# Causal masks of the score maxima moved to TensorE, with RWKV inputs mixed before the projection and q's rope products on two row halves

## The diff under test

Pieces that reach the diagonal were masked and reduced by one VectorE instruction, with a read of the accumulator after it. Now PE adds the mask to the bank with a bfloat16 product of the identity and the mask, and VectorE does a plain reduction. Where the diagonal piece is at most 256 keys wide, two heads share a bank and a reduction. Pieces are ordered by head pair, and are 160 instead of 192. How far pieces run ahead of the steps is now counted in stages (1.5, then 0.75), and in the opening fewer pieces are inserted.

RWKV: the projections used two weight sets, scaled by mix and 1 - mix, on the own and the former column. Now ScalarE writes the former column scaled, VectorE adds the own one times mix, and each projection is one product. The weights of q's latent and rope products are doubled, so that raw products use rows 0 to 63 and swapped ones rows 64 to 127; the latent of k and v has the rows of its half. The placer takes the free bank whose reader was placed longest ago, before it was the one used longest ago.

```diff
-PIECES = [(s, h, i, k) for s, (c, g) in enumerate(STAGES) for h in range(HG)
-          for i in range(QB * c, QB * (c + 1)) for k in range(i // HB + 1)]
+def pieces_of(s):
+    c, g = STAGES[s]
+    out = []
+    for pair in range(0, HG, 2):
+        for i in range(QB * c, QB * (c + 1)):
+            out += [(s, i, k, (h,)) for k in range(i // HB) for h in (pair, pair + 1)]
+            heads = [(pair, pair + 1)] if i % HB < HB // 2 else [(pair,), (pair + 1,)]
+            out += [(s, i, i // HB, hs) for hs in heads]
+    return out
...
-LEAD = 12
+LEAD, LATE_LEAD = 1.5, 0.75
+LATE_FROM = 6
...
-        if t >= FIRST_PIECES:
+        if t >= FIRST_PIECES and t % 2 == 0:
             pieces_to(done + 1)
...
-            oldest = sorted(open_, key=lambda b: last_use[b])
+            oldest = sorted(open_, key=lambda b: (read_at[reader_of(holds[b])] if holds[b] is not None and is_free(b) else last_use[b]))
...
             def rope_rows(kind, u):
-                w, src = (w_qrope, qkvT[k][Q0:P, :]) if x_ == 0 else (w_krope, xT[k])
+                w, src = (w_qrope, qT[k]) if x_ == 0 else (w_krope, xT[k])
+                half = slice(0, P) if x_ == 1 else slice(0, Q0) if kind == "raw" else slice(Q0, P)
...
-                give(nc.tensor.matmul(ps[:, :], w[:, start:start + P], src, start=True, stop=True), kind, u)
+                give(nc.tensor.matmul(ps[:, :], w[half, start:start + P], src[half, :], start=True, stop=True), kind, u)
...
             def piece(n):        # PE
-                wide = max(width, 2 * P)
-                nc.tensor.matmul(a_ps[n % A_RING][:, 0:wide], q_stack[i // HB][0:FLAG_ROW + 1, HG * g + h, i % HB * P:(i % HB + 1) * P],
-                                 k_stack[kh][0:FLAG_ROW + 1, HG * g + h, 0:wide],
-                                 start=True, stop=True).then_inc(a_full, 1)
+                own = kh == i // HB
+                width = (i + 1) * P - kh * H if own else H
+                for k, h in enumerate(heads):
+                    cols = slice(k * Q, (k + 1) * Q) if len(heads) == 2 else slice(0, width)
+                    ins = nc.tensor.matmul(a_ps[n % A_RING][:, cols], q_stack[i // HB][0:FLAG_ROW + 1, HG * g + h, i % HB * P:(i % HB + 1) * P],
+                                           k_stack[kh][0:FLAG_ROW + 1, HG * g + h, 0:cols.stop - cols.start],
+                                           start=(k == 0 or not own), stop=not own)
+                if own:
+                    blocks = a_ps[n % A_RING][:, 0:len(heads) * Q] if len(heads) == 2 else a_ps[n % A_RING][:, 0:width]
+                    blocks = blocks.rearrange("p (h k) -> p h k", h=len(heads))[:, :, width - P:width]
+                    ins = nc.tensor.matmul(blocks, ident_b[:], future_bits[:].unsqueeze(1).broadcast_to([P, len(heads), P]),
+                                           start=False, stop=True)
+                ins.then_inc(a_full, 1)
...
             def kvr(u, name, n):
-                nc.tensor.matmul(ps[:, 0:W], w_own[:, cols], xw[u][:, 1:1 + W], start=True, stop=False)
-                give(nc.tensor.matmul(ps[:, 0:W], w_former[:, cols], xw[u][:, 0:W], start=False, stop=True), name, u)
+                give(nc.tensor.matmul(ps[:, 0:W], w_kvr[n], xw[u][:, 1:1 + W], start=True, stop=True), name, u)
...
             def turn(name):      # ScalarE, RWKV
-                    freed(nc.scalar.activation(xw[u][:, 1:1 + W], ps[:, 0:W], ACT.Copy), "turn", name)
+                        nc.scalar.activation(xw[u][:, 1:2], xw[u][:, 0:1], ACT.Copy, scale=unmix[:, 0:1])
+                    ins = nc.scalar.activation(xw[u][:, 2:1 + W], ps[:, 0:W - 1], ACT.Copy, scale=unmix[:, 0:1])
...
             def piece(n):        # VectorE
-                if kh == i // HB:
-                    ins = nc.vector.tensor_tensor_reduce(ps, ps, future_strip[:, H - width:H], 1.0, NEVER, ALU.add,
-                                                         ALU.max, accum_out=dst)
-                else:
-                    ins = nc.vector.tensor_reduce(dst, ps, AX.X, ALU.max)
-                ins.then_inc(max_done, 1)
+                src = ps[:, :].rearrange("p (h k) -> p h k", h=2)[:, :, 0:width] if len(heads) == 2 else ps[:, 0:width]
+                nc.vector.tensor_reduce(mx[:, kh, at:at + len(heads)], src, AX.X, ALU.max).then_inc(max_done, 1)
...
+            def mix(name):       # VectorE, new
+                u = int(name[-1])
+                W = widths[u]
+                dve.wait_ge(edge_moved, u + 1)
+                ps = full(dve, "turn", name)
+                freed(nc.vector.scalar_tensor_tensor(xw[u][:, 1:1 + W], ps[:, 0:W], mix_col, xw[u][:, 1:1 + W],
+                                                     ALU.mult, ALU.add), "turn", name)
```

More of the change, by code:

```diff
@@ L60 @@
 FIRST_STEP = [STEPS.index((s, 0, 0)) for s in range(NSTAGE)] + [NSTEP]
-PIECES = [(s, h, i, k) for s, (c, g) in enumerate(STAGES) for h in range(HG)
-          for i in range(QB * c, QB * (c + 1)) for k in range(i // HB + 1)]
+def pieces_of(s):
[7 more added lines that the diff above has]
+    return out
+PIECES = [piece for s in range(NSTAGE) for piece in pieces_of(s)]
 NPIECE = len(PIECES)
@@ L70 @@
 RW = P + P // 2
-EARLY = dict(w_kv=KVR, w_q=QR, w_dec=P, w_vdec=P, w_qrope=G * RW, w_krope=G * RW, w_o=C)
+EARLY = dict(w_kv=KVR, w_q=2 * QR, w_dec=P, w_vdec=P, w_qrope=G * RW, w_krope=G * RW, w_o=C)
 CONST = dict(ident=P, future_t=P, low_mask=1, flag=1, g=1)
@@ L225, in make_order @@
     put(n - 2, ("rates",))
-    put(n, ("ternary_load",), ("mix_weights",))
+    put(n, ("ternary_load",), ("unmix",))
     put(n + 6, ("ternary",))
@@ L241, in make_order @@
         s = STEPS[n][0]
[L242 to L245, removed]
+        ahead = s + (n - FIRST_STEP[s]) / (FIRST_STEP[s + 1] - FIRST_STEP[s]) + (LEAD if s < LATE_FROM else LATE_LEAD)
+        k = min(int(ahead), NSTAGE - 1)
+        more = PIECE_END[k + 1] - PIECE_END[k] if k + 1 < NSTAGE else 0
+        pieces_to(min(PIECE_END[k] + int(more * (ahead - k)), done + 3))
         order.extend(at[n])
@@ L258, in make_order @@
     order += [("gelu_table",)] + straight(ffn(2, 1)[:2]) + [("mlp", 2, 1), ("ffn_out", 2, 1), ("mlp", 1, 2), ("ffn_add", 2, 1)]
-    order += straight(rwkv(2)[:4]) + [("rr", 2), ("tanh", 2), ("ffn_out", 1, 2), *straight(rwkv(2)[4:5]), ("ratio", 2), ("ffn_add", 1, 2),
+    order += straight(rwkv(2)[:5]) + [("rr", 2), ("tanh", 2), ("ffn_out", 1, 2), *straight(rwkv(2)[5:6]), ("ratio", 2), ("ffn_add", 1, 2),
                                       ("store", 1)]
-    order += [("gelu_table", 2)] + straight(rwkv(2)[7:] + ffn(2, 2)) + [("store", 2)]
+    order += [("gelu_table", 2)] + straight(rwkv(2)[8:] + ffn(2, 2)) + [("store", 2)]
     spread = []
@@ L281, with reader_of @@
     ffn_out="ffn_add", rk="clamp", rv="kv_mul", rr="tanh", rwkv_out="rwkv_add")
+def reader_of(job):
+    kind, *at = job
+    if kind == "turn" and at[0].startswith("rwkv"):
+        return ("mix", *at)
+    return (READ_BY[kind], *at)
 def place(jobs):
@@ L291, in place @@
     last_use = [-1] * NSHARED
-    order, emitted = [], set()
+    order, emitted, read_at = [], set(), {}
     def emit(job):
@@ L306, in emit @@
                 kind, *at = holds[bank]
-                reader = (READ_BY[kind], *at)
+                reader = reader_of(holds[bank])
                 if kind == "content":
@@ L324, in emit @@
             open_ = range(NSHARED)
+        read_at[job] = len(order)
         order.append(job)
@@ L383, in build_program @@
         future_rows = sb("future_rows", [P, P], BF16)
-        future_strip = sb("future_strip", [P, H])
+        future_cols = sb("future_cols", [P, P])
+        future_bits = sb("future_bits", [P, P], BF16)
         w_kv, w_q = w_early[:, EARLY_AT["w_kv"]], w_early[:, EARLY_AT["w_q"]]
         w_qdec = w_early[Q0:P, EARLY_AT["w_dec"]]
-        w_kdec = w_early[0:KVR, EARLY_AT["w_dec"]]
-        w_vdec = w_early[0:KVR, EARLY_AT["w_vdec"]]
+        w_kdec, w_vdec = w_early[:, EARLY_AT["w_dec"]], w_early[:, EARLY_AT["w_vdec"]]
         g_col = consts[0:KVR, CONST_AT["g"]]
-        w_qrope = w_early[Q0:P, EARLY_AT["w_qrope"]]
+        w_qrope = w_early[:, EARLY_AT["w_qrope"]]
         w_krope = w_early[:, EARLY_AT["w_krope"]]
@@ L401, in build_program @@
         half_neg = sb("half_neg", [P, HB])
+        (kvT_pair,) = under(("kvT_pair", 2 * KVR, H))
         oT, heads, headsT = (sb(n, [P, Q])[:] for n in ("oT", "heads", "headsT"))
         heads = heads.rearrange("p (i c) -> p i c", i=QB)
-        qkvT = [sb(f"qkvT{k}", [P, H])[:] for k in range(2)]
+        qT = [sb(f"qT{k}", [P, H])[:] for k in range(2)]
+        kvT = [kvT_pair[k * KVR:(k + 1) * KVR, :] for k in range(2)]
         probs = sb("probs", [P, P_RING, 2 * Q])
@@ L437, in build_program @@
         mix_col = w_late[:, LATE_AT["mix"]]
-        w_out = w_late[:, LATE_AT["wo"]]
+        w_kvr, w_out = [w_late[:, LATE_AT[name]] for name in ("wk", "wv", "wr")], w_late[:, LATE_AT["wo"]]
         small = sb("small", [P, 6])
```

(68 more changed lines are left out.)

17 lines of the change are left out of this document (5 added, 12 removed).

## The program it belongs to

```
x = x + attention(layernorm(x))     # 16 heads of 8 content and 32 rope dimensions, causal
x = x + ffn(layernorm(x))
x = x + rwkv(layernorm(x))
x = x + ffn(layernorm(x))

kv_c = rmsnorm(x @ W_kv) * g_kv;  q_c = x @ W_q            # ranks 32 and 64
q = concat(q_c @ W_qdec, rope(q_c @ W_qrope));  k = concat(kv_c @ W_kdec, rope(x @ W_krope))
scores = where(causal, (q . k) * scale, -inf);  out = softmax(scores) @ v @ W_o

xm = x * time_mix + shift(x) * (1 - time_mix)              # RWKV input
k = exp(min(xm @ Wk.T, 60));  v = xm @ Wv.T;  r = xm @ Wr.T
```

## Baseline

| | |
|---|---|
| time, median of 3 runs | 319.51 us (319.33 to 321.66) |
| the profiled execution: its time, its span | 322.71 us, 320.8 us |
| TensorE (PE) busy | 278.7 us, 87% |
| weight loads (PEld) busy | 177.9 us, 55% |
| VectorE (DVE) busy | 193.1 us, 60% |
| ScalarE (ACT) busy | 149.8 us, 47% |
| GpSimd (POOL) busy | 76.5 us, 24% |
| mean granted clock of the cores | 0.957 to 0.973 |

### Profiler output for the unedited kernel

One profiled execution on the slowest core, in us unless ns is written; L12 is line 12 of the kernel. 1 busy time (PEld: TensorE's weight loads), 2 busy tenths in 40 slices (PEclk: granted clock), 3 DMA queues, 4 the chain that ended last, 5 costly groups with the idle time before them and its releaser, 6 DMA issues. The chain is left out here.

```text
span 320.8 us, 5110 instructions; the slowest of 8 cores (315.7 to 320.8 us)
## 1 busy us (share of the span) xinstructions
PE 278.7 (87%) x1759; PEld 177.9 (55%) x1759; DVE 193.1 (60%) x589; ACT 149.8 (47%) x291; POOL 76.5 (24%) x76
## 2 busy tenths in 40 slices
PE   0899998978996899799998899896998988998886
PEld 0435544534554566565665657554666665556765
DVE  3128466756574897567787953968892965202370
ACT  2124544423332365453655573535566565754522
POOL 4317666643211310001249500100000002000030
PEclk9987999989587999899999999999999999999999
DMA  7943574776379588300100000000000000000000
GB/s 230 133 56 61 71 102 64 98 99 91 54 99 117 83 113 112 76 1 6 66 1 3 1 1 2 0 3 0 2 2 1 3 0 3 0 3 0 2 16 16
DMA packets 7977, 14.37 MB, mean 45 GB/s; under 512 B 1130, under 2 KB 2026, under 8 KB 7946
## 3 DMA queue, kind: packets, MB, share of 16 engines
q1 hardware_dynamic: 7104, 12.26, 25.6%
q0 software_dynamic: 272, 0.56, 1.3%
q10 hardware_dynamic: 576, 1.23, 1.2%
HBM read 4.22 MB, written 0.26 MB: 14 GB/s over the span
## 5 line engine op out<-in xcount | busy, mean ns | idle before, releaser
L907 ACT ACTIVATE probs<-b_ps 128x512 f32<-128x512 f32 (+1 forms) x160 | 86.5, 555 | 98.7 <-PE b_ps L681 57.0
L652 PE MATMUL a_ps<-k,q 121*128 121x512 f32 (+2 forms) x192 | 77.6, 431 | 11.8 <-DVE mx L1082 8.6
L1079 DVE CUSTOM_DVE_ANT_0 a_ps<-a_ps,future_strip 128x128 f32<-128x128 f32 (+3 forms) x128 | 62.2, 499 | 29.6 <-PE a_ps L652 27.9
L676 PE MATMUL b_ps<-q,k 123*128 123x256 f32 x320 | 72.2, 313 | 6.8 <-DMA q<-m_parts 5.3
L676 PEld LDWEIGHTS b_ps<-q,k 123*128 123x128 f32 x320 | 55.4, 198 | 20.2 <-issue 7.1
L1082 DVE TENSOR_REDUCE mx<-a_ps 128x1 f32<-128x512 f32 x64 | 44.0, 688 | 23.0 <-PE a_ps L652 22.0
L652 PEld LDWEIGHTS a_ps<-k,q 121*128 121x128 f32 x192 | 36.9, 200 | 36.8 <-DVE mx L1082 15.8
L700 PE MATMUL acc<-probs,v_all 128*32 128x256 f32 (+1 forms) x640 | 40.9, 370 | 0.0
L1235 POOL TENSOR_TENSOR rstd<-var_eps,half_neg 128x2 f32<-128x2 f32 (+1 forms) x10 | 8.3, 829 | 107.6 <-DVE var_eps L1011 107.5
L1251 POOL TENSOR_TENSOR rope<-rope_f,rope 128x512 fp32r<-128x512 f32 x14 | 17.9, 1277 | 40.3 <-ACT rope L885 40.3
L700 PEld LDWEIGHTS acc<-probs,v_all 128*32 128x32 f32 x640 | 16.5, 110 | 12.5 <-issue 0.7
(11 more groups left out here) (196 smaller groups left out, 357.7 us busy)
## 6 DMA issues: line engine op xcount, KB each, us to landing
q<-rope SPq DMA_DIRECT2D x12, 256.0 KB
q<-cont SPq DMA_DIRECT2D x24, 64.0 KB
k<-cont SPq DMA_DIRECT2D x24, 64.0 KB
k<-rope SPq DMA_DIRECT2D x6, 256.0 KB, 6.7
k<-probs SPq DMA_DIRECT2D x6, 256.0 KB, 5.7
table<-rope_table SPq DMA_DIRECT2D x2, 512.0 KB, 11.2
w_early<-early ACTq DMA_DIRECT2D x1, 832.0 KB, 7.6
xs<-x SPq DMA_DIRECT2D x2, 256.0 KB, 8.7
```

Source lines behind the costliest of these rows:

```text
L652: nc.tensor.matmul(a_ps[n % A_RING][:, 0:wide], q_stack[i // HB][0:FLAG_ROW + 1, HG * g + h, i % HB * P:(i % HB + 1) * P], k_stack[kh][0:F ...
L676: ins = nc.tensor.matmul(ps[:, hh * Q:(hh + 1) * Q], k_stack[j // HB][0:NROW, h, j % HB * P:(j % HB + 1) * P], q_stack[c * Q // H][0:NROW, ...
L907: nc.scalar.activation(dst, src, ACT.Exp, scale=SCALE).then_inc(probs_ready, 1)
L1079: ins = nc.vector.tensor_tensor_reduce(ps, ps, future_strip[:, H - width:H], 1.0, NEVER, ALU.add, ALU.max, accum_out=dst)
```

## Measured

Change in run time: -1.4%.

The changed kernel takes 316.31 us (median of 5 runs, 314.68 to 335.84), the kernel before beside it 321.66 us (319.33 to 322.56). The ratio is 0.9862, with a 95% interval of 0.9813 to 0.9911: 1.4% faster, about 4.4 us.

What follows compares the result with a forecast made beforehand. The prediction took TensorE (PE), busy 87% of the span, to bound the kernel, and summed 319.5 + 9 - 4 - 4 - 6 - 1 = 313.5 us, with a range of 305 to 322 us.

Steps and rivals of the forecast that it cites:

- the mask products: 96 banks on PE get a masking matmul, 32 at 0.12 us and 64 at 0.08 us: 9 us more.
- the RWKV products: Eight RWKV projections each lose their second product on PE: 4.3 us less, 1.3 us in the tail, about half taken back.
- the row halves: q's rope products on two row halves may run together: up to 1 us per unit of eight, half taken, 4 us.
- shorter waits for maxima: PE's waits for banks that a maximum has not left, 10.9 us in all, were to lose about 6 us.
- bank choice and lead: Choice of bank and the later lead of the pieces may give 1 us more.
- PE carries this work in full: PE is the bound, busy 87% of the span, so the mask products' 9 us were added whole to the time.
- The relief of VectorE: VectorE loses accumulator reads and time on masked pieces: some 23 us of 193 less.
- 18 us of accumulator reads: VectorE's accumulator reads go away, counted as 18.0 us less VectorE work.
- fewer handshakes: 160 handshakes for 192, and shorter ones, should remove about 6 of PE's 10.9 us of waits.
- 3 us in the middle: Part of the RWKV saving of 4.3 us on PE that lies outside the tail.
- 0.6 us in the tail: RWKV's saving in the tail, 1.3 us, after a VectorE pass put into the chain takes back about half.
- the two times -4: Two savings on PE, 4 us each: RWKV's second products dropped, and q's rope products on two row halves.

## Review

### Why the prediction was right in direction, and which terms were off

The prediction added 9 us for the mask products and took off 4 us for the RWKV products, 4 us for the row halves, 6 us for shorter waits for maxima and 1 us for bank choice and lead: from 319.5 to 313.5 us, 6 us less. Measured were 316.31 us, by the ratio 4.4 us less.

**The main cause: PE stands less, and is at its lower clock for less time.** In the profiled executions the span of the mean core fell by 7.4 us. PE's work fell by only 1.5 us, its idle time by 5.2 us (4.1 us of them between the first and the last stage's output) and the busy time lost to the granted clock of 0.50 by 3.6 us (3.1 us of them before the first stage's output). Its first product with the latent weights started 2.7 us later, and the tail grew by 0.2 us. The prediction forecast the shorter waits. It had no term for the clock and none for the later start, two errors that nearly cancel here, which is luck.

The clock is also part of why hardly any term is worth its work in time. From the mean granted clock of each core in all runs, with 0.50 and 1.00 as its two levels:

| kernel | span of the mean core, us | of it at the lower clock, us |
|---|---|---|
| before | 316.7 | 20.9 |
| changed | 310.5 | 15.7 |
| changed, mask products left out | 308.8 | 21.0 |
| changed, both rope products on the same rows (two runs) | 311.0 | 11.9 |
| changed, RWKV's projections as before (two runs) | 312.4 | 13.9 |
| changed, ScalarE's wait put later | 308.9 | 16.0 |
| changed, old choice of the bank | 315.4 | 20.5 |
| changed, masks, pieces and their rules as before | 313.4 | 24.8 |
| changed, masks and pieces as before, new rules | 322.9 | 33.7 |
| changed, one head per bank, new rules | 324.1 | 34.9 |

**The choice of banks: forecast with the lead at 1 us, worth 5.4 us in the changed kernel.** With the old choice of the free bank put back alone, the kernel took 322.79 us against 316.31 us, a ratio to the kernel before of 1.0029 instead of 0.9862, which is all of the gain. PE then stops twice in the opening for the bank of the transposed maxima, 2.1 and 1.9 us on every core, and the time at the lower clock rises by 4.8 us. The prediction priced waits by their total for maxima over the span, 10.9 us, and did not look for stops for other banks or for where they stand. In the kernel before there is one such stop, on every core:

```profile
61.59 0.28 PE L652 MATMUL a_ps<-k,q 121*128 121x256 f32 x1
63.52 1.95 PE L615 MATMUL shared<-probs,w_early 128*128 128x512 f32 x4 [1.65 <-DVE m_parts L1103]
```

That is 1.65 us, not the 4 us that the old choice costs in the new order. So the 5.4 us are the price of the old choice in the changed kernel, and not its share of the gain. With masks, pieces and their rules put back and the new choice kept, no such stop is left, and the kernel, which has the row halves and the mixed RWKV input as well, is 2.4 us faster than before in spite of ScalarE's early wait.

**The masks on PE: work as forecast, time overestimated.** The prediction added 9 us, from 0.12 us for each product over two blocks and 0.08 us for each over one. With the mask products left out PE's work fell by 8.9 us, but the kernel took 313.92 us, only 2.6 us less. The step that failed is that PE carries this work in full: without it PE's waits for maxima rise from 6.6 to 9.8 us (core 5), and the time at the lower clock from 15.7 to 21.0 us.

**The relief of VectorE: overestimated, the shorter waits nearly right.** Forecast were 23 us less work. The recorded lengths fell by 25 us (124.2 to 99.0), but they overlap, and the time in which the maxima keep VectorE busy fell by 9.0 us (108.1 to 99.1). The 18 us of accumulator reads were taken in full, while each starts 0.08 us before the instruction ahead of it ends. The waits for maxima fell by 4.4 us, not 6. With masks, pieces and their rules all put back, the kernel took 319.82 us, ratio 0.9924 against 0.9862. So the masks, the pairs and the rules together bring about 2 us, where the prediction had them at +9 - 6 = 3 us of loss. The intervals overlap (0.9877 to 0.997, 0.9813 to 0.9911). Against that run the changed kernel has 6.6 us more work on PE, 5.4 us less idle time and 4.5 us less lost to the clock.

**Pairs and slots belong together; the prediction saw only fewer handshakes.** In the opening the new rules put in fewer pieces, which suits pieces of two heads. With the masks on PE but one head per bank under the new rules, the kernel took 329.23 us (ratio 1.0242); with the old pieces and masks on VectorE under the new rules 328.15 us (1.0248). In both PE stood 6.9 us for the first maxima, and the granted clock was 0.50 for about 34 us of the span.

**The row halves: mechanism and work right, worth nothing that shows.** They run at the same time, 1.13 us instead of 1.98 us for a pair, for five of the eight units. The prediction took 4 us; with both products back on the same rows PE's work rose by 4.0 us, but the kernel took 317.82 us (0.9831, interval 0.9741 to 0.9922), so at most about 2 us were gained. In the traces the 4.0 us are made up for by 0.9 us less idle time and 1.5 us less lost to the clock in the opening; why PE is at the lower clock for less time with more to do stays open.

**RWKV: two thirds of the forecast in the middle, the wrong sign in the tail.** Forecast were 3 us in the middle, and 0.6 us in the tail after the mixing pass took its half. With the old projections the ratio was 0.9897 (0.9811 to 0.9982), 1.1 us more and not clear of the noise; the traces show 2.0 us more in the middle and 0.3 us less in the tail.

**A term that was missed: ScalarE's early wait, +2.9 us.** The line that converts the mask to bfloat16 stands at the start of ScalarE's program behind the mask's load, and ScalarE works in order, so the copy that feeds the first products waits too: the first product with the latent weights started 2.7 us later on the mean core and 5.5 us later on core 2. With the wait put just before the first piece, the kernel took 313.06 us (ratio 0.9772).

The total was near, 6 us less forecast and 4.4 us measured, because errors cancelled. By runs that undo one thing each, +9 and -6 were together about -2, the two times -4 were about 0 and -1, -1 was -5.4, and +2.9 was missed: -5.5 in sum. The parts depend on each other (the pairs and the rules, and the bank choice and the order above all), so this sum is a rough one, and what each would bring on the kernel before stays open.

### What to carry to other kernels

Where engines work in a fixed order, find the first point that all later work hangs on (here the first maxima), list what stops PE before it, and price a change by that list, not by busy shares over the span. Split the time of the bounding engine into work, idle time and time lost to the clock, for each kernel: here 8.9 us less work was worth 2.6 us, because the other two grew. Recorded lengths of instructions that overlap don't add up to time. A buffer is free when its reader has read it, so a placer should rank buffers by the reader's place, and a rule that places work by count must be changed with the size of a piece. A new setup instruction goes behind the work that the first products need, not in front of it because it is "setup".

### What the runs showed of the hardware

Products on disjoint halves of the rows started within 0.01 us of each other, and a pair took 1.13 us instead of 1.98. The Trainium skill, "TensorE: Matmul & The Clock Gate", section "Part 3: Packing small matmuls — row/col tiling", says that products on different row groups run concurrently in the array. The trace agrees.

A stop of PE can cost more than its length. With one head per bank PE idled 6.88 us, and the granted clock was 0.50 (1.2 GHz) in all three stretches from 70 to 100 us, although PE was busy for 9.41 and 9.74 us of the last two. The changed kernel stood 1.36 us before its first step, at 67 to 68 us; it too had a stretch at 0.50 after it, in which PE was busy throughout, but was at 0.85 and 1.00 in the next two. Less work alone did not bring a higher clock: without the mask products a core spent 21.0 us at the lower clock instead of 15.7.

An accumulator read on VectorE, 0.14 us long by the record, starts 0.08 us before the masking instruction ahead of it ends (mean of 128 on core 2), so that it adds 0.06 us.

A small load can land late: the 64 KB of the mask took 7.4 us to land before the change and 12.7 us after it, in the profiled executions of core 2, though its own size was the same. In the run with ScalarE's wait put later, with the same loads as after the change, it took 7.8 us, so the change of the kernel is not what made it slow. Before the change nothing waited for it there. The Trainium skill, "DMA: Bandwidth & Descriptors", section "Issuing engines are not separate DMA queues", says that loads issued from several engines share the same DMA engines. That fits loads in flight together here (0.72 and 0.91 mean busy share in the first two stretches of 10 us after the change). Why the load is late in one execution and not in another stays open.
